# The clamp of the queries' and keys' exponential: from GpSimd's list to VectorE's

### What is the reference?

```python
scores = softmax(x @ Wg); rw, sel = top_k(scores, 2)      # two experts for each token
xe = x_sorted[...]                                        # each expert's tokens, 128 places
q = swish(xe @ Wq.T); k = swish(xe @ Wk[e].T); v = xe @ Wv[e].T
g = log_sigmoid(xe @ Wf[e].T) / 8; slot = 1 - exp(g)
o = gsa_chunk(q, k, v, slot, g)                           # masked scores, softmax over slots, masked scores
out = sum over the two experts of rw * o, then rms_norm and Wo
```

### What was edited?

The clamp goes into VectorE's half step.

The clamp leaves GpSimd's list. VectorE does it with the same operands between the gates' softplus of unit h and the second mask of unit h-2. GpSimd's transfers are no longer interleaved with clamps. The function itself is new only in which engine it names; its semaphores stay.

```diff
@@ VectorE
+            def cut_qk(now, u):
+                v.wait_ge(*S["g_exp_qk"].at(now, u + 1))
+                v.tensor_scalar(g_ln[u % 2][:, 0], g_ln[u % 2][:, 0], 1e18, None, ALU.min
+                                ).then_inc(*S["g_cut_qk"].up(now))
@@ VectorE, half_step
                 if live(h):
                     softplus_f(now, h)
+                    cut_qk(now, h)
                 if live(h - 2):
                     mask_second(now, h - 2)
@@ GpSimd
-            def cut_qk(now, u):
-                pool.wait_ge(*S["g_exp_qk"].at(now, u + 1))
-                pool.tensor_scalar(g_ln[u % 2][:, 0], g_ln[u % 2][:, 0], 1e18, None, ALU.min
-                                   ).then_inc(*S["g_cut_qk"].up(now))
@@ GpSimd, experts
                 for h in range(UNITS):
-                    cut_qk(now, h)
                     if 8 + 4 * h < every:
                         send_rows(now, 8 + 4 * h, 4)
```

### Where does the old version spend its time?

How to read it: one execution, slowest core, us unless ns; L and a number is a source line. 1 busy time by engine, 2 the same in 40 slices (tenths; PEclk the granted TensorE clock), 3 DMA queues, 4 the chain that set the end, 5 groups by cost and what they waited for, 6 DMA issues and landing times.

```text
span 1809.0 us, 30139 instructions
## 1 busy us (share of the span) xinstructions
PE 1433.0 (79%) x12056; PEld 1020.2 (56%) x12056; DVE 1301.8 (72%) x2665; ACT 910.5 (50%) x1885; POOL 313.3 (17%) x265
## 2 busy tenths in 40 slices
PE   4496799999866957978956779999996768579686
PEld 2456677777645525544435467777775545345443
DVE  1867699999757679376366759999986667783944
ACT  3453677777534511532563627777763445215144
POOL 0031631153311110000001136113514110100000
PEclk9795899999977967988977859999998878689798
DMA  9800111110000000000000001111101000000000
GB/s 300 233 13 6 46 39 31 31 53 22 23 11 1 9 1 1 2 1 1 1 24 1 1 18 53 31 30 39 44 19 30 1 1 1 1 1 1 1 1 24
DMA packets 79067, 51.75 MB, mean 29 GB/s; under 512 B 5968, under 2 KB 76506, under 8 KB 78672
## 3 DMA queue, kind: packets, MB, share of 16 engines
q1 hardware_dynamic: 74832, 41.82, 8.0%
q0 software_dynamic: 4096, 8.00, 1.5%
HBM read 19.20 MB, written 31.00 MB: 28 GB/s over the span
## 4 chain that ended last, share of the span: by engine, by line
PE 53%; DVE 35%; ACT 4%; issue 3%; POOL 2%; DMA 1%; SPq 1%; POOLq 0%; DVEq 0%
DVE arena L1796 8%; PE PS L784 7%; PE PS L997 6%; DVE arena L1654 4%; PE PS L1025 4%; PE PS L743 3%; PE PS L727 3%; PE PS L489 3%; PE PS L771 2%; DVE stats L1368 2%; PE PS L792 2%; DVE arena L1490 2%; PE PS L1015 2%; PE PS L823 2%; DVE arena L1488 2%
## 5 line engine op out<-in xcount | busy, mean ns | idle before, releaser
L1345 ACT ACTIVATE arena<-PS 128x512 f32<-128x512 f32 x256 | 133.4, 626 | 252.9 <-PE PS L997 252.9
L1832 DVE SCALAR_TENSOR_TENSOR arena<-PS,arena 128x128 f32<-128x128 f32 x224 | 63.5, 343 | 159.3 <-PE PS L1025 159.3
L1909 POOL TENSOR_SCALAR arena<-arena 128x512 f32<-128x512 f32 x64 | 95.1, 1485 | 362.4 <-ACT arena L1207 362.3
L971 PE MATMUL PS<-arena 32*128 32x256 f32 x1024 | 102.9, 533 | 53.7 <-DVE arena L1796 42.5
L1796 DVE TENSOR_REDUCE arena<-PS 128x8 f32<-128x2048 f32 x64 | 142.3, 2284 | 0.3
L784 PE MATMUL PS<-arena 128*128 128x128 f32 (+1 forms) x1024 | 127.9, 278 | 13.0 <-DVE arena L1654 13.0
L784 PEld LDWEIGHTS PS<-arena 128*128 128x128 f32 x1024 | 119.1, 191 | 25.2 <-DVE arena L1654 25.2
L971 PEld LDWEIGHTS PS<-arena 32*128 32x128 f32 x1024 | 63.4, 253 | 92.1 <-DVE arena L1796 74.9
L997 PE MATMUL PS<-arena 32*128 32x256 f32 x1024 | 102.0, 400 | 14.5 <-ACT arena L1345 8.4
L1855 POOL TENSOR_TENSOR arena<-arena,consts 128x512 f32<-128x512 f32 x16 | 24.7, 1542 | 505.4 <-ACT arena L1124 505.4
L1654 DVE TENSOR_TENSOR arena<-PS,consts 128x1024 f32<-128x1024 f32 x64 | 78.3, 1224 | 42.2 <-PE PS L771 42.2
(11 more groups left out here) (267 smaller groups left out, 3630.3 us busy)
## 6 DMA issues: line engine op xcount, KB each, us to landing
sent<-zero SPq DMA_DIRECT2D x8, 1024.0 KB, 10.3
made<-zero SPq DMA_DIRECT2D x8, 1024.0 KB, 10.3
made<-arena SPq DMA_DIRECT2D x60, 128.0 KB, 1.8
arena<-sent SPq DMA_DIRECT2D x52, 128.0 KB, 2.1
weights<-w_pack SPq DMA_DIRECT2D x1, 3592.0 KB, 11.5
x_in<-x SPq DMA_DIRECT2D x8, 256.0 KB, 6.1
out<-xs SPq DMA_DIRECT2D x8, 256.0 KB, 2.4
consts<-const_pack SPq DMA_DIRECT2D x1, 1320.0 KB, 13.4
```

Source lines behind the costliest of these rows:

```text
L971: mm = pe.matmul(bank(j, h)[:, t * T:(t + 1) * T], lhsT=m_Q[j][lanes, q, at:at + P], rhs=m_K[j][lanes, q, b * T:(b + 1) * T], start=True, ...
L1345: act.activation(m_P[j][:, 4 * (n % 2) + h].rearrange("p k t -> p (k t)"), bank(j, h), ACT.Exp, scale=float(SD) ** -0.5).then_inc(*S[f"m_e ...
L1909: pool.tensor_scalar(g_ln[u % 2][:, 0], g_ln[u % 2][:, 0], 1e18, None, ALU.min).then_inc(*S["g_cut_qk"].up(now))
```

### How long did it take before?

| What | Value |
|---|---|
| time of the profiled execution, its span | 1810.77 us, 1809.0 us |
| busy: TensorE, VectorE, ScalarE, GpSimd | 1433.0, 1301.8, 910.5, 313.3 us |
| chain that ended last: TensorE, VectorE, GpSimd | 53%, 35%, 2% |
| GpSimd's clamp L1909 | 64 times, 95.1 us busy, 1485 ns each |
| ScalarE's wait for it ahead of L1211 | 115.0 us in 64 times |
| VectorE's clamp of the gates L1625, same shape | 64 times, 28.1 us busy, 439 ns each |
| one half step in the middle of the pipeline | 9.12 us (chain of waits: L784 starts at 296.17, then at 305.30) |
| 195 to 369 us, 174.00 us long | TensorE busy 169.67, VectorE 164.09, ScalarE 130.85, GpSimd 52.92; granted clock 1.00 |
| the expert pipelines in the trace | about 174 to 485 us, and again from about 1065 us |

### Did it help?

The kernel needs nearly the same time, 0.34% more.

The changed kernel takes 1816.40 us (median of 7 runs, 1815.0 to 1817.07) against 1809.85 us for the kernel before (7 runs, 1808.74 to 1811.45): a ratio of 1.0034, with a 95% interval of 1.0022 to 1.0046. It is 6.6 us slower. The profiled execution spans 1814.8 us, 5.8 us more than the one before.

What follows compares the result with a forecast made beforehand. The prediction took TensorE to bound the middle of the expert pipeline, with half steps of 9.12 us. Some 18 us gained at the round starts less 13 us of clamps gave 5 us faster: 1804.5 us, range 1797 to 1813.

Steps and rivals of the forecast that it cites:

- the sum: Whole kernel: 18 us gained at the round starts less 13 us paid in the half steps, net 5 us faster.
- The start of the round: First clamp behind eight row transfers: moving it saves 7.3 us of waiting, about 2 us of clock a round.
- The price: Each half step: 0.33 us of clamp on VectorE lengthens it by 0.24, in some 54 half steps, 13 us.
- The slack: VectorE in a half step: about 0.1 us, not 0.40, since decayed shares must reach TensorE's transposes L800.
- The way to slower: Nil slack, no clock gain: 60 half steps cost 20 us against 14.6 saved, 1816 us; slower's chance 0.18.

### Why was the prediction wrong?

It forecast 5 us less, 1804.5 us, and the kernel took 1816.4, 6.6 us more. **The main cause is a cost that the sum didn't have: GpSimd's sums of rows lost their pace.** With nothing but a wait put back, so that the two sums and the weighing of each round again stand behind a clamp, the kernel took 1802.74 us against 1808.79: 6 us faster than the kernel before instead of 6.6 us slower. The wait alone is worth 12 us. That the time then lies near the forecast is in part luck: in that kernel's profile the pipelines grew by 17.0 us, where 13 were forecast, the starts gave back 18.5, and the rest of the kernel came out 4.7 us shorter, which the sum didn't have and whose cause isn't shown.

- *The start of the round saves 7.3 us of waiting and about 2 us of clock, 18 us in both.* Right: 9.2 and 9.3 us were saved. With the first two clamps of each round alone on VectorE the kernel took 1789.82 us, 19.0 us less than before. The eight matmuls behind the gap took 1.16 us instead of 2.08, and TensorE's granted clock from there to the first mask was 1.00 instead of 0.59.
- *The price is a clamp on VectorE in each half step, 13 us.* This is the step that failed: it took VectorE's clamp for the whole price. The clamp did cost 13.6 us, in the half steps that had nothing else to lengthen them. But in GpSimd's in-order list the clamp was also what let the work behind it go, once in a half step. Without it GpSimd got through its fetches early, and its first sum ran at 369 us of the trace instead of 407, in the stretch where VectorE works from SBUF to SBUF: in the first round three of its instructions took 2.17, 1.75 and 2.12 us instead of 0.68, 0.69 and 0.42. TensorE stood idle for 2.44 and 1.47 us meanwhile, and its granted clock was 0.50 at the start of the next half step. So two half steps took 14.16 and 10.37 us (12.68 and 11.17 in the second round) instead of 9.2. That is 11.5 us. The weighing did the same on a smaller scale: an instruction of 0.69 us took 1.05, in four half steps.
- *The slack is about 0.1 us, since the shares must reach the transposes L800.* The size was nearly right, 0.24 us forecast and 0.27 measured, but this release was not the last one. With GpSimd's sums paced again and the shares made early enough for L800 the half step didn't shrink; it went from 9.40 to 9.46 us. With the division of the outputs moved ahead of the slots as well it fell to 9.12 us, and the kernel to 1789.47. TensorE's first scores wait for that division: they started 0.62 us after it before the change and 0.56 us after it in the changed kernel. So its slack was 0.06 us, and 0.33 us of clamp less 0.06 is the 0.27 us that a half step grew. The division was not moved by itself, so what the shares' wait would then have cost isn't shown.
- *The way to slower is no slack and no clock, 1816 us.* The time came out at that figure by another road: the clock did come back, and there was a little slack.

The Trainium skill, page "SBUF — State Buffer", section "Who interferes with whom", states that VectorE and GpSimd share a pair of SBUF ports as an exclusive lock, that a VectorE instruction with two SBUF inputs contends with a GpSimd instruction that reads SBUF, and that a `tensor_scalar` can contend with GpSimd in a two-port mode. By the same section of the Trainium skill a VectorE instruction with at most one SBUF input outside these modes doesn't contend with GpSimd, and neither does a `tensor_reduce` on trn2. The traces agree: the slots L1652 and the shares L1686, with two SBUF inputs, and the gates' clamp L1625, a `tensor_scalar`, were stretched to about 2 us, while in the kernel with the wait put back a PSUM reader such as the second mask L1666 (1.22 us) and the reduction L1679 (0.69 us) ran beside the same sums at their usual length. In which mode L1625 ran no run here shows.

### What carries over to other kernels?

Before an instruction is taken off an engine, ask what its wait was pacing: the work behind it in that engine's list will run at another time, and must be looked at against what the other engines do then. A gain at a pipeline's start and a price in each of its steps are best separated, by making the change for the first steps alone: two clamps out of 32 gave all of the gain and none of the price. And in a full pipeline an engine's idle time isn't its slack: 0.40 us idle ahead of the first mask, 0.06 us ahead of the release that came last, and another order of the same instructions removed the whole 0.27 us that a half step had grown.

### What did the runs show of the hardware?

Where two instructions collided they didn't share: by their ends in the changed kernel, VectorE and GpSimd took turns, one instruction each. VectorE's slots L1652 ended at 371.59, 0.54 us after GpSimd's first sum L1898 had ended at 371.05; its second L1901 then took 1.59 us and the next L1898 2.34, against 1.28 and 1.89 to 1.90 with the wait put back. So both lists lost time, and VectorE's three short instructions, 1.8 us of work, took 6 us.

The wait that a trace names need not be the one that binds. In the changed kernel each half step showed a wait of the weight loads of L800 for the shares, 0.29 us, and none of L771 for the division; removing the first wait alone changed nothing for the better, and removing both gave everything back.
